# Attention output of a transformer layer: normalisations moved from VectorE to ScalarE, residual additions from GpSimd to VectorE

## What was changed

Both normalisations become `scale * x + shift` on ScalarE, with shift = -mean * scale made by a new VectorE operation per chunk (`offsets`). The residual additions of all chunks are on VectorE, those of the first seven were on GpSimd. The constant of the query normaliser is added as a tensor. The order of the statistics and the steps is kept.

```diff
-        STAT = 2 * TPC + 1
+        STAT = 2 * TPC + 2
 # gpsimd
-            def residual(e, tiles): ...
-                if e1 is not None and c < NCH and (g, t) in ((1, 0), (1, 1)):
-                    residual(e1, (2 * t, 2 * t + 1))
 # scalar
+            def normal_output(e, tiles):
+                act.wait_ge(d_stat1, STAT * (e + 1))
+                for t in tiles:
+                    act.activation(acc[:, t, :], acc[:, t, :], ACT.Identity, bias=shift1[:, t:t + 1],
+                                   scale=rstd1[:, t:t + 1]).then_inc(a_y, 1)
+            def normal_residual(e, tiles):
+                act.wait_ge(d_stat2, STAT * (e + 1))
...
+                    act.activation(norm_rows(e)[:, t, :], acc[:, t, :], ACT.Identity, bias=shift2[:, t:t + 1],
+                                   scale=rstd2[:, t:t + 1]).then_inc(a_norm, 1)
 # scalar, in slot, between queries and queries_high
+                if e1 is not None and (g, t) in ((0, 3), (1, 0)):
+                    normal_output(e1, (0, 1) if t == 3 else (2, 3))
+                if e1 is not None and (g, t) in ((1, 3), (2, 0)):
+                    normal_residual(e1, (0, 1) if t == 3 else (2, 3))
 # vector
-                dve.tensor_scalar(norm[:, :], norm[:, :], NORM_EPS, None, ALU.add).then_inc(d_rn, 1)
+                dve.tensor_tensor(norm[:, :], norm[:, :], eps[:, :], ALU.add).then_inc(d_rn, 1)
...
-            def normal_output(e, tiles): ...
-            def normal_residual(e, tiles): ...
+            def offsets(e, v, deviation, shift, steps, done):
+                dve.wait_ge(deviation, e + 1)
+                dve.wait_ge(done, TPC * e)
+                r, to = (rstd1, shift1) if shift == 1 else (rstd2, shift2)
+                dve.scalar_tensor_tensor(out=to[:, :], in0=v[:, :, 0], scalar=-1.0, in1=r[:, :],
+                                         op0=ALU.mult, op1=ALU.mult).then_inc(steps, 1)
 # vector, in slot, ahead of queries
                     if (g, t) == (0, 3):
-                        normal_output(e1, (0, 1))
+                        offsets(e1, mv1, p_rstd1, 1, d_stat1, a_y)
                     if (g, t) == (1, 0):
-                        normal_output(e1, (2, 3))
-                        if c == NCH:
-                            residual(e1, (0, 1))
+                        residual(e1, (0, 1))
                     if (g, t) == (1, 1):
-                        if c == NCH:
-                            residual(e1, (2, 3))
-                        statistics(e1, (0, 1), stats2, d_stat2, d_norm)
+                        residual(e1, (2, 3))
+                        statistics(e1, (0, 1), stats2, d_stat2, a_norm)
...
                     if (g, t) == (1, 3):
-                        normal_residual(e1, (0, 1))
-                    if (g, t) == (2, 0):
-                        normal_residual(e1, (2, 3))
+                        offsets(e1, mv2, p_rstd2, 2, d_stat2, a_norm)
```

More of the change, by code:

```diff
@@ L114, in phase_attention @@
         ident, ones, before_me = sb("ident", [P, P]), sb("ones", [P, P]), sb("before_me", [P, P])
-        power = sb("power", [P, TPC])
+        power, eps = sb("power", [P, TPC]), sb("eps", [P, HPG])
+        shift1, shift2 = sb("shift1", [P, TPC]), sb("shift2", [P, TPC])
         wk_h, wk_l, wv_h, wv_l = (shared_w[:, 2 * i:2 * i + 2, :].rearrange("p a (b n) -> p (a b) n", n=HD2)
@@ L201, in phase_attention @@
         p_rstd1, p_rstd2 = sem("p_rstd1"), sem("p_rstd2")
-        d_y, mid, d_norm = sem("d_y"), sem("mid"), sem("d_norm")
+        a_y, d_mid, a_norm = sem("a_y"), sem("d_mid"), sem("a_norm")
         t_xn, a_xn = sem("t_xn"), sem("a_xn")
@@ L375, in load_res @@
                     sp.wait_ge(st_zero, 16 * 2 * G)
-                sp.wait_ge(mid, max(TPC * e + t - 1, 0))
+                sp.wait_ge(d_mid, max(TPC * e + t - 1, 0))
                 sp.dma_start(x_res[:, t % 2, :], d["x"][e * TPC + t, :, :]).then_inc(in_res[t % 2], 16)
@@ L444, in slot @@
                     if g == 1 and e is not None:
-                        sp.wait_ge(mid, TPC * (e + 1))
+                        sp.wait_ge(d_mid, TPC * (e + 1))
                         sp.wait_ge(st_mid, 16 * e)
@@ L514, in _ @@
         def _(pool):
+            pool.memset(eps[:, :], NORM_EPS)
             pool.memset(power[:, :], -0.5).then_inc(p_set, 1)
@@ L552, in turned_low @@
                                    turned_of(a, t)[:, 0, :, :].bitcast(F32), ALU.subtract).then_inc(p_ft, 1)
[L554 to L558, removed]
             def scatter(e, first, last):
@@ L586, in slot @@
                 if e1 is not None and (g, t) == (0, 2):
-                    pool.wait_ge(d_stat1, STAT * (e1 + 1))
-                    pool.wait_ge(d_y, TPC * e1)
+                    pool.wait_ge(d_stat1, STAT * e1 + STAT - 1)
+                    pool.wait_ge(a_y, TPC * e1)
                     pool.tensor_tensor(rstd1[:, :], mv1[:, :, 1], power[:, :], ALU.pow).then_inc(p_rstd1, 1)
                 if e1 is not None and (g, t) == (1, 2):
-                    pool.wait_ge(d_stat2, STAT * (e1 + 1))
-                    pool.wait_ge(d_norm, TPC * e1)
+                    pool.wait_ge(d_stat2, STAT * e1 + STAT - 1)
+                    pool.wait_ge(a_norm, TPC * e1)
                     pool.tensor_tensor(rstd2[:, :], mv2[:, :, 1], power[:, :], ALU.pow).then_inc(p_rstd2, 1)
@@ L712, in evacuate @@
                     act.wait_ge(st_mid, 16 * e)
-                    act.wait_ge(d_norm, TPC * e)
+                    act.wait_ge(a_norm, TPC * e)
                 act.activation(acc[:, t, :], out_ps[t][:, :], ACT.Copy).then_inc(a_ev, 1)
+            def normal_output(e, tiles):
[5 more added lines that the diff above has]
+                act.wait_ge(d_stat2, STAT * (e + 1))
+                if e < NCH - 1:
+                    act.wait_ge(st_slots, 16 * TOPK * TPC * e)
+                act.wait_ge(t_xn, TPC * e)
+                if e == NCH - 1:
+                    act.wait_ge(p_sw, 2 * PIECES)
+                for t in tiles:
+                    act.activation(norm_rows(e)[:, t, :], acc[:, t, :], ACT.Identity, bias=shift2[:, t:t + 1],
+                                   scale=rstd2[:, t:t + 1]).then_inc(a_norm, 1)
             def keep_turned_norm(e, t, ps):
@@ L994, in statistics @@
                     else:
-                        dve.wait_ge(mid, TPC * e + t + 1)
+                        dve.wait_ge(d_mid, TPC * e + t + 1)
                     dve.bn_stats(st_[:, t, :], acc[:, t, :]).then_inc(steps, 1)
@@ L1013, in residual @@
                     dve.wait_ge(in_res[t % 2], 16 * (2 * e + t // 2 + 1))
[L1014 to L1026, removed]
+                    dve.wait_ge(a_y, TPC * e + t + 1)
+                    dve.tensor_tensor(acc[:, t, :], acc[:, t, :], x_res[:, t % 2, :], ALU.add).then_inc(d_mid, 1)
             def quads(ap):
@@ L1160, in slot @@
                     if (g, t) == (0, 1):
-                        statistics(e1, (0, 1), stats1, d_stat1, d_y)
+                        statistics(e1, (0, 1), stats1, d_stat1, a_y)
                     if (g, t) == (0, 2):
-                        statistics(e1, (2, 3), stats1, d_stat1, d_y)
+                        statistics(e1, (2, 3), stats1, d_stat1, a_y)
                         aggregate(e1, stats1, mv1, d_stat1)
                     if (g, t) == (0, 3):
-                        normal_output(e1, (0, 1))
+                        offsets(e1, mv1, p_rstd1, 1, d_stat1, a_y)
                     if (g, t) == (1, 0):
-                        normal_output(e1, (2, 3))
-                        if c == NCH:
-                            residual(e1, (0, 1))
+                        residual(e1, (0, 1))
                     if (g, t) == (1, 1):
-                        if c == NCH:
-                            residual(e1, (2, 3))
-                        statistics(e1, (0, 1), stats2, d_stat2, d_norm)
+                        residual(e1, (2, 3))
+                        statistics(e1, (0, 1), stats2, d_stat2, a_norm)
                     if (g, t) == (1, 2):
-                        statistics(e1, (2, 3), stats2, d_stat2, d_norm)
+                        statistics(e1, (2, 3), stats2, d_stat2, a_norm)
                         aggregate(e1, stats2, mv2, d_stat2)
                     if (g, t) == (1, 3):
-                        normal_residual(e1, (0, 1))
-                    if (g, t) == (2, 0):
-                        normal_residual(e1, (2, 3))
+                        offsets(e1, mv2, p_rstd2, 2, d_stat2, a_norm)
                 if e2 is not None and (g, t) == (0, 1):
@@ L1315, in turn_norm @@
             def turn_norm(e, t, ps):
-                pe.wait_ge(d_norm, TPC * e + t + 1)
+                pe.wait_ge(a_norm, TPC * e + t + 1)
                 for b in range(KC):
```

## What the kernel has to compute

```python
x = x + layernorm(attn(layernorm(x)))      # 4 x 1024 tokens, 512 wide, 16 query heads, 4 key heads
x = x + layernorm(ffn(layernorm(x)))       # 32 experts, 4 per token, and a shared block
# attn: sq = elu(q) + 1, sk = elu(k) + 1
#   kv = sum over tokens of sk^T v;  k_sum = sum over tokens of sk
#   attn = (sq kv) / (sq . k_sum + 1e-6) @ Wo.T
# layernorm(x) = (x - mean) / sqrt(var + 1e-5)
```

## Where the time went without the edit

| | |
|---|---|
| median of three runs | 1895.95 us (1895.68 to 1897.28) |
| profiled execution | 1891.85 us, span 1890.1 us |
| busy: TensorE, VectorE, ScalarE, GpSimd | 1765.7, 1296.0, 717.6, 712.6 us |
| L1008, first normalisation on VectorE, x32 | median 540 ns |
| L1025, second normalisation on VectorE, x28 and x4 | median 541 and 534 ns |
| L558, residual addition on GpSimd, x28 | median 1312 ns |
| L1015, residual addition on VectorE (last chunk), x4 | median 682 ns |
| L714, copy of an output tile on ScalarE, x32 | median 598 ns |
| L924, normaliser constant on VectorE, x128 | mean 316 ns; 170 ns in most steps seen |

### One profiled run, no edit

The page is one execution under the profiler, slowest core; times in us unless marked ns, Lnnn a source line. Parts: engine busy times, 40 slices in busy tenths (PEclk is TensorE's granted clock), DMA queues, the critical chain, the costliest instruction groups (busy, mean ns, idle before and its releaser), DMA issues. The chain is left out here.

```text
span 1890.1 us, 26891 instructions
## 1 busy us (share of the span) xinstructions
PE 1765.7 (93%) x8625; PEld 1456.1 (77%) x8625; DVE 1296.0 (69%) x3320; ACT 717.6 (38%) x1232; POOL 712.6 (38%) x565
## 2 busy tenths in 40 slices
PE   7889999998989998999998989978989997999998
PEld 5678878877877877877886777767779996778886
DVE  5556666587578588668667669664157886587776
ACT  3334433233332333433333333332345554444443
POOL 1233220034215016214106116242367776665553
PEclk9989999999999999999999999988989998999999
DMA  5449984465556445564544557511189996443222
GB/s 188 144 157 342 336 324 160 161 232 189 190 204 227 150 144 199 205 225 164 199 161 168 200 218 237 190 35 46 42 282 326 322 316 239 134 127 95 86 74 91
DMA packets 139983, 355.78 MB, mean 188 GB/s; under 512 B 26582, under 2 KB 37718, under 8 KB 128344
## 3 DMA queue, kind: packets, MB, share of 16 engines
q1 hardware_dynamic: 101752, 309.33, 46.6%
q10 hardware_dynamic: 17632, 33.04, 5.0%
q0 software_dynamic: 20480, 11.94, 2.3%
HBM read 256.34 MB, written 153.09 MB: 217 GB/s over the span
## 5 line engine op out<-in xcount | busy, mean ns | idle before, releaser
L66 PE MATMUL a_q_ps<-a_wq,a_xq 128*128 128x512 f32 x512 | 203.2, 397 | 6.3 <-DMA a_wq<-wq_split 6.3
L67 PE MATMUL a_q_ps<-a_wq,a_xq 128*128 128x512 f32 x512 | 202.8, 396 | 0.0
L68 PE MATMUL a_q_ps<-a_wq,a_xq 128*128 128x512 f32 x512 | 202.4, 395 | 0.0
L909 DVE SCALAR_TENSOR_TENSOR a_sq<-a_q_exp,a_sq 128x512 f32<-128x512 f32 x128 | 95.0, 742 | 153.9 <-ACT a_sq L700 152.8
L698 ACT ACTIVATE a_q_exp<-a_q_ps 128x512 f32<-128x512 f32 x128 | 76.5, 598 | 320.3 <-PE a_q_ps L68 283.6
L540 POOL TENSOR_TENSOR shared_weights<-a_raw,shared_weights 128x512 fp32r<-128x512 f32 x64 | 83.2, 1300 | 276.4 <-ACT shared_weights L680 276.0
L919 DVE SCALAR_TENSOR_TENSOR a_q_exp<-a_sq,a_ksum 128x128 f32<-128x128 f32 x512 | 178.5, 402 | 0.0
L1845 POOL DMA_INDIRECT s_got<-expert_rows,slot_all x128 | 143.1, 1118 | 70.0 <-issue 34.4
L934 DVE TENSOR_TENSOR a_st<-a_tr_ps,a_st 128x512 fp32r<-128x512 f32 x128 | 88.0, 688 | 103.2 <-ACT a_st L705 103.0
L523 POOL TENSOR_TENSOR a_rstd<-a_mv,a_power 128x1 f32<-128x1 f32 x32 | 17.6, 551 | 344.6 <-DVE a_mv L852 341.6
L66 PE MATMUL a_out_ps<-a_mo_high,a_st 128*128 128x512 f32 x320 | 135.0, 422 | 5.9 <-DVE a_st L934 5.9
(11 more groups left out here) (309 smaller groups left out, 4968.5 us busy)
## 6 DMA issues: line engine op xcount, KB each, us to landing
a_wq<-wq_split SPq DMA_DIRECT2D x56, 1024.0 KB, 7.0
x_turned_split<-shared_weights SPq DMA_DIRECT2D x32, 512.0 KB, 2.6
a_xq<-x_turned_split SPq DMA_DIRECT2D x32, 512.0 KB, 5.3
slot_rows<-a_x_res SPq DMA_DIRECT2D x8, 2048.0 KB, 13.7
e_x_in<-slot_rows SPq DMA_DIRECT2D x32, 512.0 KB, 5.4
e_up<-in_up SPq DMA_DIRECT2D x32, 512.0 KB, 5.8
e_down<-in_down SPq DMA_DIRECT2D x32, 512.0 KB, 4.7
expert_rows<-e_y ACTq DMA_DIRECT2D x32, 512.0 KB, 6.1
```

Source lines behind the costliest of these rows:

```text
L66: pe.matmul(out, lhs[0], rhs[0], start=first, stop=False, skip_group_check=True)
L67: pe.matmul(out, lhs[0], rhs[1], start=False, stop=False, skip_group_check=True)
L68: return pe.matmul(out, lhs[1], rhs[0], start=False, stop=last, skip_group_check=True)
L909: dve.scalar_tensor_tensor(out=sq[:, s % 2, :], in0=q_exp[:, :], scalar=1.0, in1=sq[:, s % 2, :], op0=ALU.min, op1=ALU.add).then_inc(d_sq, 1)
```

## Expected

Matmuls were taken to bound the attention stage (TensorE busy 93%), so only its waits count. 8 to 9 us gained at three places, less 2 to 3 us at the end, gave about 6 us less: 1889.5 us, range 1882 to 1897.

## On the chip

New time over old: 0.9952, so close to no change.

The changed kernel takes 1884.55 us (median of 8 runs, 1882.0 to 1889.81), the kernel before 1895.53 us beside it (8 runs, 1889.43 to 1897.28). The ratio of the mean times is 0.9952, 95% interval 0.9935 to 0.9968: about 9 us or 0.5% faster (the medians lie 11 us apart).

A forecast was written before the change was run, and what follows sets the result against it.

The forecast's parts named there:

- the three places: Second query step of three chunks making the state anew: VectorE 2.5 to 3 us earlier, TensorE waits 8 to 9 less.
- overlap with GpSimd: At the three places: removing it saves about 0.5 us there and 1 to 1.5 us in the normalisation just before.
- The constant: Query normaliser: adding it as a tensor changes an operation of 0.17 us that is off the path.
- ScalarE's price: The two normalisations cost ScalarE 0.6 us each, with ScalarE busy 38%.
- The end of the stage: Attention stage's end: normalisation ahead of the next activation in ScalarE's queue delays the final normalisation, 2 to 3 us more.
- The feared case: ScalarE's queue, blocked in eight chunks, delays query activations 1 to 2 us each, tail 4 us: 1902 us; slower 0.10.

## Review

### Why the prediction was right in direction and range, and which term was mis-sized

**The time.** 1889.5 us was forecast, 6 us less than before, within 1882 to 1897; it is 1884.55 us, with a ratio of 0.9952 (0.9935 to 0.9968), 9 us less. The direction, the range and the three places were right; the gain was half as large again.

**The main cause.** GpSimd's residual additions held VectorE up in three steps in which TensorE waits for VectorE ahead of a state product. These three waits were 14.9 us and are 3.1 us; TensorE's idle time between the first and the last output copy fell from 54.1 to 42.5 us, with its busy time within 1.3 us of before. Taking the additions off GpSimd carries the larger part of it, and it counts in full only with the relief of VectorE beside it: with the residual additions alone on VectorE the three waits fell to 7.6 us and the idle time to 49.1 us, with the normalisations alone on ScalarE they stayed at 15.3 and 54.7 us, with both and nothing else they were 3.2 and 39.6 us and the time 0.9954 of before. Alone, the first leaves VectorE with two normalisations and two additions, 2.5 us, in one step; the second leaves GpSimd's additions where they were. In time the first move alone is not told from before (0.9987, 0.9963 to 1.001), at a lower mean granted clock (0.9676 against 0.9695).

**The step that failed: the size of the gain at the three places.** The prediction gave 2.5 to 3 us each, 8 to 9 us; it was 11.8 us (14.9 less 3.1). It had read one of the three on VectorE's timeline, where VectorE waits for GpSimd's results (1.82 and 0.49 us), and took the other two to be the same. They are not. At the one it had read the gain was 1.8 us (4.9 to 3.1), less than forecast, as in the changed kernel a multiplication of VectorE ahead of the product took 2.07 us in place of 0.69 us there, beside a subtraction of GpSimd; at the other two it was 5.0 us each. So the sum came as near as it did partly by luck. At those two places TensorE waited not for the low half of the state product, as the prediction had it, but for VectorE's read of the transposed inputs just behind it in VectorE's list, and VectorE was late there for another reason: it had the query normaliser's constant to add, 128x4 values, and this operation of 0.17 us stood for 4.41 us while GpSimd ran the end of a scatter, two additions and a subtraction without a gap. It needs no result of them. The prediction had counted overlap with GpSimd as the smaller part of its price; at these two places it was the main one.

That GpSimd's row is the cause, and not the operation, is shown from several sides. With the additions off GpSimd and nothing else changed, the constant stood for 1.29 us there. With the additions left on GpSimd and the normalisations moved, another operation, of 128x128 values and 0.28 us elsewhere, stood for 4.45 us. With additions of the same size left on GpSimd in the changed kernel, of which nothing is used, 6.2 us of the 11.6 us of idle time came back, and the time was 1.0006 of before (0.9987 to 1.0025). How the 11.8 us divide between this and the waiting for results is not shown further.

The Trainium skill has a rule for this, in "SBUF — State Buffer", "Who interferes with whom": an operation of VectorE with two inputs in SBUF contends with a GpSimd operation that reads SBUF, and the loser blocks fully. This case's traces agree for the tensor form (4.40 us for a 0.16 us addition), and the scalar form, with one tensor input, stood as long (4.41 us).

**The constant.** The prediction held its change of form to be off the path. So it was: alone it gave 1.0012 of before (0.9992 to 1.0032) and an idle time of 54.2 us. But the operation itself, by its mean of 316 ns against 170 ns in most steps, was the mark of the trouble, and it stands among VectorE's operations of the kernel before.

**ScalarE's price.** It was put at 0.6 us for each normalisation, after a copy of the same size; it is 0.81 us, with scale and bias read per row, where the copy takes 0.60 us. "ScalarE: Activation LUTs" of the Trainium skill, in the section "What ACT_TABLE_LOAD costs", gives a time for immediate scale and bias and adds about 93 ns for each one that is a pointer; an estimate by that page is 186 + 2 x 93 + 0.833 x 512 = 799 ns, and the trace has 812 ns. Off the path no price of it shows: no row of TensorE's waits in the loop names a normalisation on ScalarE.

**The end of the stage.** 2 to 3 us were forecast for ScalarE's queue, and it is 2.4 us: 36.6 us before from the last output copy to the last logits' exponential, 39.0 us after. With the last chunk's normalisations back on VectorE it was 36.7 us. The feared case, in which ScalarE's queue delays the query activations in each of the eight chunks, did not come.

### What to carry to other kernels

Where GpSimd and VectorE run elementwise work side by side, look for VectorE's operations with a maximum far over the median: a tiny one may stand through a whole row of GpSimd's operations, and if the bottleneck waits behind it, work on GpSimd is not free. Moving that work onto VectorE pays most when something as large leaves VectorE in the same step: here the three waits fell by 7.3 us with the additions moved alone, not at all with the normalisations moved alone, and by 11.7 us with both. And when several waits look alike by their size, read each of them on the timeline, down to the operation that ends it, before one stands for all.

### What was not expected of the hardware

A VectorE addition of 128x4 values stood for 4.41 us, from the middle of a scatter of GpSimd (0.97 us) through two additions (2.54 us together) and a subtraction (1.27 us), not only through the one that was running; it ended within 0.1 us of the last. It does not always stand to the end of such a row: beside a pair of additions of which nothing is used (431.94 to 434.20 us) it stood for 1.51 us and ended at 433.04 us. Beside other work of GpSimd it stood for 0.4 to 2.0 us, and in most steps it took 0.17 us. The form of the addition made no difference (4.41 us with a scalar, 4.40 us with a tensor).
